# Final sums of the expert results: five of sixteen tiles on GpSimd, transfers on two queues

## The edit

Tiles 2, 5, 8, 11 and 14 are summed by GpSimd, with three tensor_tensor instructions each (multiply both choices by their weights, add one, add the other); VectorE keeps the other eleven. The loads are issued by two queues, SP's (tiles 0, 3, 6, 9, 12, 15, then 5, 11) and ScalarE's (tile 2, then 1, 4, 7, 10, 13, then 8, 14). SP stores VectorE's tiles and ScalarE's queue stores GpSimd's. The instruction that finishes weight2 now raises a semaphore, on which VectorE and GpSimd wait.

```diff
+FINAL_POOL = (2, 5, 8, 11, 14)
+FINAL_DVE = tuple(t for t in range(16) if t not in FINAL_POOL)
...
+        def load_results(eng, tiles):
+
+            for i in range(3):
+                eng.wait_ge(y2_scattered[i], 16 * len(range(i, len(down_units), 3)))
+            for t in tiles:
+                eng.dma_start(y_both[:, t, :, :],
+                              y_choices[0:2 * NT * P, :].rearrange("(k t p) d -> p t k d", k=2, p=P)[:, t]).then_inc(y_both_loaded[t], 16)
...
-            for i in range(3):
-                sp.wait_ge(y2_scattered[i], 16 * len(range(i, len(down_units), 3)))
-            for t in range(NT):
-                sp.dma_start(y_both[:, t, :, :],
-                             y_choices[0:2 * NT * P, :].rearrange("(k t p) d -> p t k d", k=2, p=P)[:, t]).then_inc(y_both_loaded[t], 16)
-            for t in range(NT):
-                sp.wait_ge(finished, t + 1)
+            load_results(sp, FINAL_DVE[0::2])
+            load_results(sp, FINAL_POOL[1::2])
+            for n, t in enumerate(FINAL_DVE):
+                sp.wait_ge(finished, n + 1)
                 sp.dma_start(out[t // TB, t % TB * P:(t % TB + 1) * P, :], x[:, t, :]).then_inc(out_stored, 16)
-            sp.wait_ge(out_stored, 16 * NT)
+            sp.wait_ge(out_stored, 16 * len(FINAL_DVE))
...
+            pool.wait_ge(hots2_ready, 2)
+            for t in FINAL_POOL:
+                pool.wait_ge(y_both_loaded[t], 16)
+                both = y_both[:, t, :, :]
+                link(pool.tensor_tensor(both, both, bc(weight2[:, t, :], 2, D), ALU.mult))
+                link(pool.tensor_tensor(x[:, t, :], x[:, t, :], both[:, 0, :], ALU.add))
+                pool.tensor_tensor(x[:, t, :], x[:, t, :], both[:, 1, :], ALU.add).then_inc(finished_pool, 1)
...
+            load_results(act, FINAL_POOL[0:1])
+            load_results(act, FINAL_DVE[1::2])
+            load_results(act, FINAL_POOL[2::2])
+            for n, t in enumerate(FINAL_POOL):
+                act.wait_ge(finished_pool, n + 1)
+                act.dma_start(out[t // TB, t % TB * P:(t % TB + 1) * P, :], x[:, t, :]).then_inc(out_stored_pool, 16)
+            act.wait_ge(out_stored_pool, 16 * len(FINAL_POOL))
...
-            link(dve.tensor_tensor(weight2[:, :, :], weight2[:, :, :], keep[:, :, :], ALU.mult))
+            dve.tensor_tensor(weight2[:, :, :], weight2[:, :, :], keep[:, :, :], ALU.mult).then_inc(hots2_ready, 1)
+            dve.wait_ge(hots2_ready, 2)
...
-            for t in range(NT):
+            for t in FINAL_DVE:
                 dve.wait_ge(y_both_loaded[t], 16)
```

More of the change, by code:

```diff
@@ L371, in build @@
         finished = sem("finished")
+        finished_pool = sem("finished_pool")
+        out_stored_pool = sem("out_stored_pool")
         banks = [ring_psum[:, i, :] for i in range(NRING)] + [acc_psum[:, i, :] for i in range(2)]
```

## What the kernel has to compute

```
h1 = gelu(einsum('ech,efh->ecf', buf, moe_w1))
h2 = einsum('ecf,ehf->ech', h1, moe_w2)
out_ent = h2[exp_idx, pos_c] * (gate * keep)[:, None]      # two chosen experts of each token
moe_out = zeros((T, H)).at[tok].add(out_ent)
return hidden_after_attn + moe_out
```

## Baseline

| what | before |
|---|---|
| median of 3 runs (lowest, highest) | 1028.57 us (1025.01, 1028.92) |
| the profiled execution's own time | 1028.95 us |
| its span | 1027.1 us |
| TensorE busy in the span | 847.8 us (83%) |
| VectorE (DVE) busy | 735.1 us (72%) |
| GpSimd (POOL) busy | 310.7 us (30%) |
| last scatter issued | 1003.80 us |
| first load of y_both issued | 1006.21 us |
| last VectorE instruction begins | 1024.50 us |
| loads of y_both: 16 of 256 KB, median issue to landing | 5.8 us |
| stores of the output: 16 of 128 KB, median issue to landing | 4.0 us |

### One profiled run, no edit

How to read it: one execution, slowest core, us unless ns; L and a number is a source line. 1 busy time by engine, 2 the same in 40 slices (tenths; PEclk the granted TensorE clock), 3 DMA queues, 4 the chain that set the end, 5 groups by cost and what they waited for, 6 DMA issues and landing times.

```text
span 1027.1 us, 13043 instructions
## 1 busy us (share of the span) xinstructions
PE 847.8 (83%) x4098; PEld 584.0 (57%) x4098; DVE 735.1 (72%) x1961; ACT 437.9 (43%) x845; POOL 310.7 (30%) x355
## 2 busy tenths in 40 slices
PE   4899999999999997869992979889773526999990
PEld 3653574366437643747771547556562425888880
DVE  5778788898889767565554447677768985676665
ACT  2465457636654664433331323232320103676760
POOL 1100020012002002365545881211304244666640
PEclk9899999999999999779996889999886756999996
DMA  7000000000000000427984410000000231464617
GB/s 245 21 1 21 0 21 21 21 21 1 21 0 1 21 1 1 204 86 243 299 215 144 163 52 1 0 1 21 1 21 0 93 112 40 161 240 157 229 64 260
DMA packets 47923, 82.89 MB, mean 81 GB/s; under 512 B 5776, under 2 KB 36496, under 8 KB 47600
## 3 DMA queue, kind: packets, MB, share of 16 engines
q1 hardware_dynamic: 39664, 60.15, 17.0%
q0 software_dynamic: 7760, 20.85, 6.9%
q10 hardware_dynamic: 432, 1.05, 0.3%
HBM read 60.14 MB, written 21.89 MB: 80 GB/s over the span
## 4 chain that ended last, share of the span: by engine, by line
PE 61%; DVE 27%; issue 4%; DMA 3%; ACT 3%; POOL 2%; DVEq 0%; SPq 0%; ACTq 0%; POOLq 0%
PE acc_psum L563 6%; PE ring_psum L902 4%; PE ring_psum L552 4%; PE ring_psum L771 4%; PE ring_psum L521 4%; PE ring_psum L790 3%; PE ring_psum L921 3%; PE ring_psum L553 3%; PE ring_psum L506 3%; DVE psums L1600 2%; PE ring_psum L727 2%; PE acc_psum L727 2%; DVE rden L1606 2%; PE ring_psum L800 2%; PE ring_psum L739 2%
## 5 line engine op out<-in xcount | busy, mean ns | idle before, releaser
L1600 DVE TENSOR_TENSOR psums<-psums,probs 128x1024 f32<-128x1024 f32 x88 | 107.8, 1225 | 34.0 <-ACT probs L1233 27.5
L1233 ACT ACTIVATE probs<-ring_psum,mbias,rkey 128x512 f32<-128x512 f32 x128 | 92.5, 776 | 58.7 <-PE ring_psum L553 46.1
L563 PE MATMUL acc_psum<-probs,vals 128*64 128x512 f32 x384 | 101.6, 622 | 0.0
L552 PE MATMUL ring_psum<-qhi,kstack 128*128 128x512 f32 x192 | 85.4, 445 | 11.3 <-DVE rden L1606 7.7
L552 PEld LDWEIGHTS ring_psum<-qhi,kstack 128*128 128x128 f32 x192 | 36.5, 190 | 74.8 <-issue 55.7
L553 PE MATMUL ring_psum<-qlo,kstack 128*128 128x512 f32 x192 | 76.4, 398 | 0.0
L1074 POOL TENSOR_SCALAR rowhot<-iota,rrow 128x128 f16<-128x128 f32 x24 | 13.9, 600 | 194.7 <-DVE rtile L1678 194.7
L771 PE MATMUL ring_psum<-ctx_t,uT 128*128 128x512 f32 x100 | 54.1, 689 | 6.2 <-ACT uT L1197 6.2
L1098 POOL DMA_INDIRECT xg<-h_rows,source x47 | 44.5, 946 | 39.0 <-PE ring_psum L719 33.0
L790 PE MATMUL ring_psum<-ctx_n,cprobT 128*128 128x256 f32 x240 | 55.7, 386 | 0.0
L1160 POOL DMA_INDIRECT y_choices<-y,y_to x40 | 40.3, 1008 | 48.3 <-DVE y L2040 41.2
(11 more groups left out here) (370 smaller groups left out, 1988.3 us busy)
## 6 DMA issues: line engine op xcount, KB each, us to landing
w<-in_w SPq DMA_DIRECT2D x32, 512.0 KB, 6.0
y_rows<-ysb SPq DMA_DIRECT2D x47, 128.0 KB, 4.2
ctx_in<-in_ctx SPq DMA_DIRECT2D x8, 512.0 KB, 4.0
e_gu<-in_e_gu SPq DMA_DIRECT2D x1, 4096.0 KB, 12.8
ctx_t<-in_ctxT SPq DMA_DIRECT2D x8, 512.0 KB, 5.3
ctx_n<-in_ctx SPq DMA_DIRECT2D x8, 512.0 KB, 6.0
y_choices<-zeros SPq DMA_DIRECT2D x1, 4096.0 KB, 16.5
y_both<-y_choices SPq DMA_DIRECT2D x16, 256.0 KB, 5.8
```

Source lines behind the costliest of these rows:

```text
L552: pe.matmul(bank, kstack[:, hh, j * P:(j + 1) * P], qhi[:, hh, :], start=True, stop=False)
L563: last = pe.matmul(acc_psum[h * DH0:(h + 1) * DH0, m % 2, :], vals[:, j, (2 * p + h) * DH0:(2 * p + h + 1) * DH0], probs[:, n % 3, h, :], ...
L1233: act.activation(probs[:, n % 3, h, :], ring.bank(key), ACT.Exp, bias=lbias[:, :] if j < TB else mbias[:, b, j - TB:j - TB + 1], scale=rke ...
L1600: dve.tensor_tensor(dst, dst, src, ALU.add).then_inc(psums_added, 1)
```

## Measured

Run time went up by 1.2%.

| | before | after |
|---|---|---|
| median (lowest to highest) of 4 runs each | 1026.79 us (1022.73 to 1028.92) | 1039.55 us (1037.64 to 1041.49) |
| ratio, 95% interval | | 1.0125 (1.0097 to 1.0153) |
| span of the profiled execution | 1027.1 us | 1035.9 us |
| from the issue of the last scatter to the end of the span | 23.3 us | 35.5 us |

The kernel became slower by 1.25%, some 12.8 us; 1030.5 us had been forecast. The last scatter begins at 1003.80 us before and at 1000.35 us after, so the two executions are compared from that point. Counted so, the tail grew by 12.2 us (35.55 less 23.30), nearly all of the 12.8 us that the medians differ by.

The account below looks back on a forecast made before the run. Bound by VectorE's chain of sums beside full DMA engines; after the change, tile 5 landing near 1016.7 us, four GpSimd tiles in 10.6 us to 1027.3 and the last store near 1029.4 gave 1030.5 us, range 1026.5 to 1033.5.

Parts of the forecast that it names:

- The program ends 2.1 us behind the last sum: End of the kernel: after GpSimd's last sum at 1027.3 us only the last store follows, ending near 1029.4 us.
- Tile 5, GpSimd's second, lands late, near 1016.7 us, and holds GpSimd up: Final loads: some 14 loads pass before tile 5 lands, 9.6 us; GpSimd stands still from about 1012.3 us until then.
- the traffic at 381 GB/s from the first byte: DMA traffic of the final loads: 3.67 MB before tile 5 lands, taking 9.6 us at 381 GB/s.
- GpSimd takes 2.65 us a tile, four tiles in 10.6 us: GpSimd's final sums: 1.05 + 0.73 + 0.72 us and small gaps a tile; four tiles after tile 5 lands, to 1027.3 us.
- VectorE is done by about 1018 us: VectorE's final sums: five tiles fewer, 4.6 us, so its chain is done by about 1018 us and no longer sets the end.
- the hole in the traffic: Early final loads, 173 GB/s at 1010 us: if filled, about 1027 or 1025.5 us; if it stays, about 1032.5 us.

## Review

### Why the prediction was wrong

**The main cause.** The change gave GpSimd work until the end of the kernel, and behind its last instruction GpSimd's closing drain (the instruction that closes an engine's part of the program) takes some 10 us: 10.65 us in the changed kernel, of which about 8 us lie behind everything else. Before, the same drain (11.07 us) ran under VectorE's sums. Shown three ways: with this drain alone left out of the changed kernel the time fell from 1039.55 to 1031.10 us; with one tiny write by GpSimd added at the end of the kernel before, and nothing else, the ratio to before was 1.0079, 8 us; and with an extra drain put ahead of GpSimd's sums, where it waits anyway, the time was 1031.81 us, and the closing drain took 0.82 us.

**The program ends 2.1 us behind the last sum: the step that failed.** The forecast let the program end 2.1 us behind the last sum, as it did when VectorE made that sum. Behind GpSimd's last sum it was 10.1 us (1025.77 to 1035.9), because the engine that now ended last has another closing cost. The drain stood in the trace of before, from 1003.6 to 1014.7 us, at the line of the block's closing, but in no list of busy time, as a drain doesn't count as busy. This term was mis-sized by 8.0 us of the 9.9 us by which the tail was forecast too short. With the drain left out the program did end 2.2 us behind GpSimd's last sum, and its 1031.10 us are near the forecast. The Trainium skill, VectorE: DVE Perf Modes, section The DRAIN you can't avoid, puts the drains that come with a kernel's preamble and postamble at "~12 ns constant, n≈57/kernel, on all 5 engines". The drains here close the program's own block, one an engine, and no run shows whether they are of that kind. SP's and ScalarE's in the changed kernel are as short (7 and 8 ns); GpSimd's is not, with 371 ns in a small program without DMAs of its own (0.31 us of it the last write) and 10.65 us here, and the measurement decides.

**Tile 5, GpSimd's second, lands late, near 1016.7 us, and holds GpSimd up: right, and a little small.** That is 12.9 us behind the last scatter of before (1003.80); measured were 14.3 behind that of the changed kernel (1014.62 less 1000.35). The forecast had the traffic at 381 GB/s from the first byte, and the stretches from 1004 to 1014 us show 312 to 383. GpSimd did stand still, for 5.59 us. With GpSimd's loads put first the kernel took 1035.65 us (ratio 1.0068) instead of 1039.55 (1.0125), so the late loads cost some 4 to 6 us.

**GpSimd takes 2.65 us a tile, four tiles in 10.6 us: nearly right.** It was 2.77 us a tile and 11.09 us in all: the multiplications took up to 1.22 us instead of 1.04 while VectorE worked too. This and the load put GpSimd's end 1.9 us later than forecast (25.4 us behind the last scatter instead of 23.5). 1.9 and 8.0 us together are the 9.9 us that were missing.

**VectorE is done by about 1018 us: wrong, and off the path.** That is 14.2 us behind the last scatter; it was 20.3. It was on no path that ended last, so that the miss did not show in the time, which is luck and not a step that held. VectorE's two instructions a tile, 0.48 us each alone, took 0.83 to 1.31 us while GpSimd summed. The Trainium skill, SBUF — State Buffer, section Who interferes with whom, says that a VectorE instruction with two inputs in SBUF contends with a GpSimd instruction that reads SBUF, and calls this contention an exclusive lock. The trace of the changed kernel agrees in that VectorE's instruction, with two such inputs, lengthened by up to 0.83 us beside GpSimd's of 0.7 to 1.2 us. GpSimd's lengthened by at most 0.18 us. That a lock is the reason is not shown by a run.

**Was there anything to gain?** Hardly, by this division. With GpSimd's tiles loaded first, the two engines side by side finished a tile per 1.16 us, and VectorE alone does one per 0.917. Even with the drain left out, the changed kernel had a ratio of 1.0036 (1.0009 to 1.0062). The second queue for loads did fill the hole in the traffic, but with it alone, and all sums on VectorE, the ratio was 0.9985 (0.9969 to 1.0000). Two tiles on GpSimd, early enough for the drain to stay hidden, gave 1.0008 (0.9990 to 1.0027).

### What to carry to other kernels

Before an engine gets work at the end of a kernel, look at what it does after its last instruction: ask the trace for the line under which the closing of the program's block is filed, and add the drain found there to that engine's end. A GpSimd that has issued as many DMAs as here (167) should be done some 10 us before the others, or drain early, where it waits anyway. And price work given to GpSimd beside VectorE by rows in which both run together: here, while both summed, the two engines together were slower than VectorE by itself.

### What the runs showed of the hardware that was not expected

- GpSimd's first drain takes longer the more DMAs it has issued, also long after they have landed: 0.37 us with none, 0.46 with one, 5.05 with 167 in a small program, and 9.99 to 11.07 us in the large one with as many, each with the engine's last instruction in it. The programs with more DMAs were also longer, and no run separates the two, nor shows why the large kernel pays twice what the small program does. After a first drain a second took 0.82 us, 0.72 of it the last sum. Idle time ahead of the drain doesn't change it much (9.99 us after 20.29 us of idle time).
- VectorE's scalar_tensor_tensor of 128x256 took 0.48 us alone and up to 1.31 us in the changed kernel beside GpSimd's tensor_tensor, whose own durations there grew only from 1.04 to at most 1.22 us (128x512) and from 0.72 to 0.79 us (128x256).
